# Target one-hots of nine adjacency blocks made on ScalarE, and the slot prefill issued between two weight quarters

## The chip, the cores and the metric

The kernel runs on one core of a Trainium2 chip. The metric is the device time of one execution in microseconds. The kernel before took 1701.6 us (median of 3 runs, 1701.02 to 1704.04).

## The reference, cut to what matters

```python
xn = layernorm(x)                               # 1250 rows x 1024
x  = x + gnn(xn, edges) + performer_attention(xn)
x  = x + mixture_of_experts(layernorm(x))       # 8 experts, the best 2 of each row

def gnn(x, edges, W, b):                        # 20000 edges, dst sorted, and a self edge per node
    h = x @ W.T + b
    deg = count of each row in edges
    norm = deg[row]**-0.5 * deg[col]**-0.5
    return segment_sum(norm[:, None] * h[col], row)
```

The change touches the graph part alone, and a fill of a scratch tensor of the expert part.

## The kernel before

The 1250 rows are padded to 1280, in ten tiles of 128. The graph part builds the dense adjacency count matrix from one-hots. Its block `b` (128 targets by 1280 sources) is a sum over the edges whose target lies in those 128 nodes. The sorted edges come in groups of 128, two groups to a pair. For each pair and each half `p`, VectorE makes `ohd` (edge by target, 128x128: iota compared with the target number, L1024) and `ohs` (edge by source, 128x1280, L1026), and TensorE multiplies them in three matmuls (L1351) of 512, 512 and 256 columns into PSUM. How many pairs a block has is read at run time, so the engines each have a loop over the pairs of a block: `one_hots(b)` on VectorE (L1014 on), `graph_block(b)` on TensorE (L1334 on). Each starts with three register loads from `rngi`. `ohs` and `ohd` hold two pairs. VectorE waits for `oh_free`, TensorE for `oh_ready`, both against a value worked out from the loop's counter.

The ten blocks are set between the 40 tiles of the product h = xn @ W.T: block 0 stands before the transposes of xn, block 1 to 9 stand before tiles 3, 7, 10, 14, 17, 21, 24, 28 and 31 (`BREAKS`). A tile is 24 matmuls of 256 columns (L1389 to L1391). The weights come in four quarters of eight slabs. SP loads a slab into a ring of four (L417), ScalarE rounds it (`high_quarter`, L794), and GpSimd takes the rest (`low_quarter`, L629), which frees its place in the ring: slab i is issued once the rest of slab i-4 was taken.

ScalarE's order is written out by hand: layernorm sums, `high_quarter(0)`, `keep_block(0)`, 20 copies of transposed xn, `high_quarter(1)`, and then the 40 tiles' copies out of PSUM (L824) with `keep_block(b)` (L801) ahead of the copy of tile `BREAKS[b-1]`, and the last two `high_quarter` ahead of the copies of tiles 11 and 22. The h tiles take turns in two PSUM banks: TensorE begins tile i once tile i-2 was copied out. A block needs the PSUM of block b-2 to have been copied.

Later the blocks are applied to h (L1401, 20 steps `u` of ten fp32 matmuls, two records each). For each step SP loads a tile `xrow` (`load_x`, L442), GpSimd adds a bias to it (L663), VectorE adds the product (L1056), and SP stores it (`store_y`, L446); there are three `xrow` buffers, and `load_x(u)` waits until the store of step u-3 has landed. At u = 10, ahead of `store_y(10)`, SP issues the loads of two attention weights and then the prefill of `slot_y` (L466): four copies from DRAM to DRAM of 1280, 1280, 1280 and 640 rows of 4 KB. The expert part waits for it much later (`slots_filled`).

Of the kernel before, what the change touches and what calls it, by code (L numbers as in the profile page):

```python
# [8 lines left out]
P = 128  # L9
N, D = 1250, 1024  # L10
TT = -(-N // P)
NP = TT * P
LAST = N - (TT - 1) * P
KT = D // P
# [7 lines left out]
PAIRS = -(-EDGES // PAIR) + 1  # L22

MAXT = (2 * N + 2 * (P - 1)) // P + 1 + 2 * (E - 2) + 1
# [8 lines left out]
BREAKS = (3, 7, 10, 14, 17, 21, 24, 28, 31)  # L33
# [6 lines left out]
ALU = mybir.AluOpType  # L40
ACT = mybir.ActivationFunctionType
# [3 lines left out]
BF16 = mybir.dt.bfloat16  # L45
# [3 lines left out]
ds = bass.ds  # L49
# [3 lines left out]
def gps_layer(nc, x, dst_pairs, src_cols, dst_cols, wg, bg, wq, bq, wk, bk, wv, bv, wo, bo, orf,  # L53
              gate_w, gate_b, expert_w, expert_b, out):
    x2n_half = [nc.dram_tensor(f"x2n_half{c}", [NP, CW], F32, kind="Internal").ap() for c in range(NC)]
    slot_y = nc.dram_tensor("slot_y", [MAXT * P, D], F32, kind="Internal").ap()
# [3 lines left out]
    with ctx:  # L60
        def sem(name):
            return ctx.enter_context(nc.semaphore(name))

        def keep(name, shape, dt, where=ctx):
            return where.enter_context(nc.sbuf_tensor(name, shape, dt))
# [21 lines left out]
        iota = keep("iota", [P, NP], F16, s1)  # L87
        sc = keep("sc", [P, 2 * PAIRS], F32, s1)
        dc = keep("dc", [P, 2 * PAIRS], F32, s1)
# [26 lines left out]
        pb = ExitStack()  # L116
# [10 lines left out]
        pb = ExitStack()  # L127
        sci = keep("sci", [P, 2 * PAIRS], I32, pb)
        dci = keep("dci", [P, 2 * PAIRS], I32, pb)
# [17 lines left out]
        pb = ExitStack()  # L147
# [3 lines left out]
        ohd = keep("ohd", [P, 4, P], BF16, pb)  # L151
# [3 lines left out]
        dscr = keep("dscr", [P, P], F32, pb)  # L155
        rngi = keep("rngi", [1, 4, TT], I32, pb)
        spill = keep("spill", [P, 2, QW], F32, pb)
        pb.close()
        hraw = keep("hraw", [P, KT, P], F32, pa)
        hw = keep("hw", [P, 3, 2, KT, P], F32R, pa)  # L160
        pb = ExitStack()
# [82 lines left out]

        s_edges = [sem(f"s_edges{i}") for i in range(3)]
        s_x = [sem(f"s_x{t}") for t in range(TT)]
        s_bias = [sem(f"s_bias{i}") for i in range(10)]
        s_const = sem("s_const")
        s_apart = {e.engine: sem(f"s_apart{n}") for n, e in enumerate((nc.scalar, nc.gpsimd, nc.tensor))}
        s_cst2 = sem("s_cst2")  # L250
# [3 lines left out]
        s_rng = sem("s_rng")  # L254
        oh_ready = sem("oh_ready")
        oh_free = sem("oh_free")
        at_done = sem("at_done")
        at_evac = sem("at_evac")
        ln_a = sem("ln_a")
        s_degacc = sem("s_degacc")  # L260
        s_deg = sem("s_deg")
        s_degcol = sem("s_degcol")
        s_dis = sem("s_dis")
# [74 lines left out]
        slots_filled = sem("slots_filled")  # L338
# [66 lines left out]
        def _(sp):  # L405
# [6 lines left out]
                sp.dma_start(biasT[:, i, :], b).then_inc(s_bias[i], 16)  # L412
            for i in range(NQ * KT):
                q, k = i // KT, i % KT
                if i >= 4:
                    sp.wait_ge(w_ready, i - 3)
                sp.dma_start(raw_g[:, i % 4, :], wg[q // 2, k, :, (q % 2) * QW:(q % 2 + 1) * QW]).then_inc(w_raw[i % 4], 16)  # L417
# [41 lines left out]
            for u in range(NC * TT):  # L459
                if u == TT:  # L460
                    for i, w in ((1, wv), (2, wq)):
                        sp.wait_ge(a_w, START + i)
                        sp.dma_start(hraw[:, :, :], w[0]).then_inc(a_raw, 16)
                    for r0 in range(0, MAXT * P, NP):
                        n = min(NP, MAXT * P - r0)
                        sp.dma_start(slot_y[r0:r0 + n, :], x[0:n, :]).then_inc(slots_filled, 16)  # L466
                store_y(u)
                if u == TT - 3:
                    sp.wait_ge(xb_ready, TT)
                    sp.dma_start(bob[:, :], bo[:, CW:D].broadcast_to([P, CW])).then_inc(s_bias[4], 16)  # L470
                if u + 3 < NC * TT:
                    load_x(u + 3)
# [92 lines left out]
            for t in range(TT):  # L565
                n = LAST if t == TT - 1 else P
# [208 lines left out]
        def _(act):  # L775
            a = nc.scalar
# [11 lines left out]
            def high_quarter(q):  # L788
                for k in range(KT):
                    i = KT * q + k  # L790
                    act.wait_ge(w_raw[i % 4], 16 * (i // 4 + 1))
                    if q >= 2:
                        act.wait_ge(tile_done, TT * (q - 1))
                    a.activation(wqh[q % 2][:, k, :], raw_g[:, i % 4, :], ACT.Copy).then_inc(w_high, 1)  # L794

            def keep_block(b):
# [3 lines left out]
                    act.wait_ge(w_ready, NQ * KT)  # L800
                a.activation(AT[:, b, :], PB[:, 1536 * (b % 2):1536 * (b % 2) + NP], ACT.Copy).then_inc(at_evac, 1)  # L801

            high_quarter(0)
            keep_block(0)
            for i in range(2 * TT):
# [4 lines left out]
            high_quarter(1)  # L810
            for i in range(TILES):
                q, t = i // TT, i % TT
                if i in BREAKS:
                    keep_block(BREAKS.index(i) + 1)
                if i in (11, 22):
                    high_quarter(2 + i // 22)
                act.wait_ge(tile_done, i + 1)
                if i < SPILL:
                    to = h0[:, t, (q % 2) * QW:(q % 2 + 1) * QW]
                else:  # L820
                    to = spill[:, i % 2, :]
                    if i >= SPILL + 2:
                        act.wait_ge(h_stored[i % 2], 16 * ((i - SPILL) // 2))
                a.activation(to, bank(7 - i % 2, QW), ACT.Copy).then_inc(tile_evac, 1)  # L824
# [152 lines left out]
        def _(dve):  # L977
            v = nc.vector
            chain = [0]

            def link(ins):

                chain[0] += 1
                ins.then_inc(s_dchain, 1)
                dve.wait_ge(s_dchain, chain[0])
# [4 lines left out]
            dve.wait_ge(s_edges[1], 16)  # L990
            dve.wait_ge(s_edges[2], 16)
            link(v.tensor_copy(sc[:, :], sci[:, :]))
            link(v.tensor_copy(dc[:, :], dci[:, :]))

            link(v.tensor_reduce(dmin[:, :], dpf[:, :], AX.X, ALU.min))
            link(v.tensor_reduce(dmax[:, :], dpf[:, :], AX.X, ALU.max))
# [17 lines left out]
            def one_hots(b):  # L1014
                first = dve.value_load(rngi[0:1, 0, b:b + 1], min_val=0, max_val=PAIRS - 1)
                count = dve.value_load(rngi[0:1, 1, b:b + 1], min_val=1, max_val=PAIRS)
                begin = dve.value_load(rngi[0:1, 3, b:b + 1], min_val=0, max_val=PAIRS * TT)
                with dve.Fori(0, count) as i:
                    at = nc.s_assert_within(first + i, 0, PAIRS - 1, skip_runtime_bounds_check_because="first + count is at most PAIRS")
                    side = dve.snap((begin + i) & 1)  # L1020
                    for p in range(2):
                        col = 2 * at + p
                        dve.wait_ge(oh_free, 2 * (begin + i) + p + 1)
                        v.tensor_scalar(ohd[:, ds(2 * side + p, 1), :].rearrange("p a n -> p (a n)"),  # L1024
                                        iota[:, b * P:(b + 1) * P], dc[:, ds(col, 1)], None, ALU.is_equal)
                        v.tensor_scalar(ohs[:, ds(2 * side + p, 1), :].rearrange("p a n -> p (a n)"), iota[:, :],  # L1026
                                        sc[:, ds(col, 1)], None, ALU.is_equal).then_inc(oh_ready, 1)

# [155 lines left out]
            for t in range(TT):  # L1184
                p = t % 2
# [145 lines left out]
        def _(pe):  # L1331
# [3 lines left out]
            def graph_block(b):  # L1335
                s = b % 2
                first = pe.value_load(rngi[0:1, 0, b:b + 1], min_val=0, max_val=PAIRS - 1)
                count = pe.value_load(rngi[0:1, 1, b:b + 1], min_val=1, max_val=PAIRS)
                begin = pe.value_load(rngi[0:1, 3, b:b + 1], min_val=0, max_val=PAIRS * TT)
                pe.wait_ge(at_evac, b + 1)  # L1340

                for c0, n in CHUNKS:
                    mm(PB[:, 1536 * s + c0:1536 * s + c0 + n], zero[:, :], iota[:, c0:c0 + n],
                       start=True, stop=False, skip_group_check=True)
                mm(PB[:, 1536 * s + P * b:1536 * s + P * b + P], eye[:, :], eye[:, :], start=False, stop=False, skip_group_check=True)
                with pe.Fori(0, count) as i:
                    side = pe.snap((begin + i) & 1)
                    for p in range(2):
                        pe.wait_ge(oh_ready, 2 * (begin + i) + p + 1)
                        for c0, n in CHUNKS:  # L1350
                            ins = mm(PB[:, 1536 * s + c0:1536 * s + c0 + n],  # L1351
                                     ohd[:, ds(2 * side + p, 1), :].rearrange("p a n -> p (a n)"),
                                     ohs[:, ds(2 * side + p, 1), c0:c0 + n].rearrange("p a n -> p (a n)"),
                                     start=False, stop=False, skip_group_check=True)
                        ins.then_inc(oh_free, 1)

                for c0, n in CHUNKS:
                    ins = mm(PB[:, 1536 * s + c0:1536 * s + c0 + 2], zero[:, :], iota[:, 0:2],
                             start=False, stop=True, skip_group_check=True)
                ins.then_inc(at_done, 1)  # L1360

            graph_block(0)
            for i in range(2 * TT):
# [4 lines left out]
                for q in range(4):  # L1368
                    k = 4 * (i % 2) + q
                    ins = nc.tensor.transpose(bank(3 + i % 4)[:, q * P:(q + 1) * P], xn_tile(t)[:, k * P:(k + 1) * P], ident[:, :])  # L1370
                ins.then_inc(xt_done, 1)
            pe.wait_ge(xt_low, 2 * TT)
            for i in range(TILES):
# [3 lines left out]
                if i == DEG_AT:  # L1377
                    pe.wait_ge(s_pchain, TT + 1)
                    pe.wait_ge(at_evac, TT + 1)
                    for c0, n in CHUNKS:  # L1380
                        ins = mm(PB[:, c0:c0 + n], ones[:, :], degacc[:, c0:c0 + n], start=True, stop=True)
# [297 lines left out]
```

## Time and profile before

| | us |
|---|---|
| median of the runs | 1701.6 |
| the profiled execution, its own time | 1704.1 |
| its span | 1702.0 |
| TensorE busy | 1491.4 (88%) |
| VectorE busy | 754.2 (44%) |
| ScalarE busy | 438.2 (26%) |
| GpSimd busy | 347.0 (20%) |
| mean granted TensorE clock | 0.95 |

All times in the views are microseconds from the start of the span. "PE" is TensorE's matmuls, "PEld" its weight loads, "DVE" VectorE, "ACT" ScalarE, "POOL" GpSimd, "SPq" the queue of SyncE. A "q" behind an engine's name marks an instruction of its sequencer (register work, branches). "idle before" is the time that the engine stood still ahead of an instruction, with what the profile takes to have ended it; "issue" means that the profile shows nothing that it waited for.

### The profile page before, as it was taken

To read this page: it belongs to the slowest core of one execution; us is meant where nothing else is said; L and a number is where in the kernel's file an instruction comes from. 1 tells how busy PE (TensorE), PEld (TensorE's weight loads), DVE (VectorE), ACT (ScalarE), POOL (GpSimd) and SP (SyncE) were. 2 spreads that over 40 slices of the span, in tenths; PEclk is the share of its full clock that TensorE was granted. 3 is DMA by queue.
4 is the path that set the end of the run, shared out by engine and by line. 5 is a ranking of instruction groups with operands and counts; after the bars stand their busy time and mean duration, and the time that the engine had idled before them with its cause. 6 is when DMAs were issued, how large, how long until landed. Compare 5 with 4: busy or idle time off the path is not lost.

```text
span 1702.0 us, 25127 instructions
## 1 busy us (share of the span) xinstructions
PE 1491.4 (88%) x7987; PEld 1180.0 (69%) x8051; DVE 754.2 (44%) x1413; ACT 438.2 (26%) x727; POOL 347.0 (20%) x330
## 2 busy tenths in 40 slices
PE   4787888999388999999999999999799679999990
PEld 1466676644136888888888888888688568888870
DVE  6856544220003445454444444434545424454436
ACT  6311111110001323232333232323223202332320
POOL 5612121121021101111110101000404311111233
PEclk9999999999789999999999999999899679999995
DMA  3100011315921000000000000000433515566648
GB/s 142 34 16 16 10 34 35 143 62 189 315 87 41 26 13 25 12 25 12 25 18 19 25 12 25 0 0 1 141 108 110 200 50 194 207 221 251 237 166 293
DMA packets 54830, 150.64 MB, mean 89 GB/s; under 512 B 7130, under 2 KB 14250, under 8 KB 54480
## 3 DMA queue, kind: packets, MB, share of 16 engines
q1 hardware_dynamic: 48096, 127.20, 21.2%
q0 software_dynamic: 6688, 22.83, 4.3%
q8 instruction: 28, 0.46, 0.1%
q14 instruction: 18, 0.15, 0.0%
HBM read 119.72 MB, written 48.64 MB: 99 GB/s over the span
## 4 chain that ended last, share of the span: by engine, by line
PE 75%; DVE 8%; issue 5%; another core or an unknown queue 3%; ACT 2%; DMA 2%; POOL 2%; DVEq 1%; SPq 0%; ACTq 0%; POOLq 0%
PE PB L1401 8%; PE PB L1430 6%; PE PB L1432 6%; PE PB L1431 6%; PE PB L1606 5%; PE PB L1607 5%; PE PB L1609 5%; PE PB L1489 4%; PE PB L1351 3%; PE PB L1466 3%; PE PB L1389 2%; PE PB L1390 2%; PE PB L1391 2%; PE PB L1412 2%
## 5 line engine op out<-in xcount | busy, mean ns | idle before, releaser
L1430 PE MATMUL PB<-xh,hw 128*128 128x512 f32 (+1 forms) x576 | 207.0, 359 | 4.9 <-POOL orfl L687 4.9
L1401 PE MATMUL PB<-h,AT 128*128 128x512 f32 x400 | 175.1, 600 | 35.2 <-DVE xrow L1056 34.1
L1431 PE MATMUL PB<-xl,hw 128*128 128x512 f32 (+1 forms) x576 | 205.1, 356 | 0.0
L1432 PE MATMUL PB<-xh,hw 128*128 128x512 f32 (+1 forms) x576 | 205.0, 356 | 0.0
L1401 PEld LDWEIGHTS PB<-h,AT 128*128 128x128 f32 x400 | 76.9, 193 | 132.8 <-issue 96.0
L1606 PE MATMUL PB<-mwh,mth 128*128 128x512 f32 x368 | 149.2, 405 | 1.3 <-issue 1.3
L1607 PE MATMUL PB<-mwl,mth 128*128 128x512 f32 x368 | 144.7, 393 | 0.0
L1351 PE MATMUL PB<-ohs,ohd 128*128 x471 | 104.7, 344 | 42.2 <-DVE ohs L1026 28.1
L868 ACT ACTIVATE qf<-PB,biasT 128x512 f32<-128x512 f32 (+1 forms) x48 | 29.6, 617 | 406.0 <-PE PB L1432 346.4
L656 POOL CAST hw<-hraw 128x1024 fp32r<-128x1024 f32 x24 | 25.9, 1079 | 490.6 <-PE PB L1432 482.2
L1430 PEld LDWEIGHTS PB<-xh,hw 128*128 128x128 f32 x576 | 109.6, 190 | 20.7 <-POOL orfl L687 5.7
L1432 PEld LDWEIGHTS PB<-xh,hw 128*128 128x128 f32 x576 | 109.5, 190 | 15.6
L1431 PEld LDWEIGHTS PB<-xl,hw 128*128 128x128 f32 x576 | 109.6, 190 | 15.0
L1351 PEld LDWEIGHTS PB<-ohs,ohd 128*128 x534 | 51.4, 97 | 94.4 <-issue 76.2
L1609 PE MATMUL PB<-mwh,mtl 128*128 128x512 f32 x368 | 114.3, 392 | 0.0
L1024 DVE TENSOR_SCALAR ohd<-iota,dc 128x128 f16 x178 | 70.7, 397 | 93.5 <-PE PB L1351 82.1
L1026 DVE TENSOR_SCALAR ohs<-iota,sc 128x1280 f16 x178 | 108.0, 606 | 0.0
L1056 DVE SCALAR_TENSOR_TENSOR xrow<-PB,dis,xrow 128x512 f32<-128x512 f32 x20 | 15.0, 750 | 198.2 <-PE PB L1401 144.7
L1389 PE MATMUL PB<-wqh,xh 128*128 128x256 f32 x320 | 92.9, 290 | 3.6 <-ACT h L824 1.9
L1390 PE MATMUL PB<-wql,xh 128*128 128x256 f32 x320 | 92.0, 288 | 0.0
L1391 PE MATMUL PB<-wqh,xl 128*128 128x256 f32 x320 | 91.8, 287 | 0.0
L1265 DVE TENSOR_TENSOR mtl<-PB,mth 128x512 fp32r<-128x512 f32 x48 | 33.1, 689 | 129.0 <-ACT mth L956 124.9
(227 smaller groups left out, 2902.9 us busy)
## 6 DMA issues: line engine op xcount, KB each, us to landing
mraw<-expert_w SPq DMA_DIRECT2D x64, 512.0 KB, 8.1
slot_y<-ybuf SPq DMA_DIRECT2D x46, 256.0 KB, 3.4
xrow<-x SPq DMA_DIRECT2D x20, 256.0 KB, 3.0
y_scratch<-xrow SPq DMA_DIRECT2D x20, 256.0 KB, 2.0
yrow<-y_scratch SPq DMA_DIRECT2D x20, 256.0 KB, 2.8
x2n_half<-xhat SPq DMA_DIRECT2D x20, 256.0 KB, 2.5
out<-x SPq DMA_DIRECT2D x9, 512.0 KB
AT<-wg SPq DMA_DIRECT2D x32, 128.0 KB, 2.2
```

The costliest lines, as they stand in the source:

```text
L1026: v.tensor_scalar(ohs[:, ds(2 * side + p, 1), :].rearrange("p a n -> p (a n)"), iota[:, :], sc[:, ds(col, 1)], None, ALU.is_equal).then_in ...
L1351: ins = mm(PB[:, 1536 * s + c0:1536 * s + c0 + n], ohd[:, ds(2 * side + p, 1), :].rearrange("p a n -> p (a n)"), ohs[:, ds(2 * side + p, 1 ...
L1389: mm(o, xh[:, k, at], wqh[q % 2][:, k, :], start=(k == 0), stop=False)
L1390: mm(o, xh[:, k, at], wql[q % 2][:, k, :], start=False, stop=False)
L1391: ins = mm(o, xl[:, k, at], wqh[q % 2][:, k, :], start=False, stop=(k == KT - 1))
L1401: ins = mm(bank(4 + u % 2), AT[:, b, t * P:(t + 1) * P], hh[c][:, b, :], start=(b == 0), stop=(b == TT - 1))
L1430: mm(bank(i, n), hw[:, wi, 0, k, :], xh[:, k, c0:c0 + n], start=(k == 0), stop=False)
L1431: mm(bank(i, n), hw[:, wi, 0, k, :], xl[:, k, c0:c0 + n], start=False, stop=False)
L1432: ins = mm(bank(i, n), hw[:, wi, 1, k, :], xh[:, k, c0:c0 + n], start=False, stop=(k == KT - 1))
L1606: mm(y[c], mth[:, k, :], mwh[par][:, k, c * CW:(c + 1) * CW], start=(k == 0), stop=False)
L1607: mm(y[c], mth[:, k, :], mwl[par][:, k, c * CW:(c + 1) * CW], start=False, stop=False)
L1609: ins = mm(y[c], mtl[:, k, :], mwh[par][:, k, c * CW:(c + 1) * CW], start=False, stop=(k == KT - 1))
```

## The change

For blocks 1 to 9 VectorE no longer makes `ohd`. ScalarE makes it in a loop of its own, `target_hots(b)`, which it enters ahead of the copy of tile `BREAKS[b-1] - 1`. Per pair it squares iota minus target for both halves (two instructions of 128x128 into the new buffer `apart2`), waits for them, waits until both halves of the side are free, and writes the positive part of one minus the square (128x256) to `ohd`. The loop has three waits, and its own three register loads. For all ten blocks TensorE waits for `ohd_ready` besides `oh_ready` ahead of each half. In block 0 VectorE still makes `ohd`, as a sum compared with zero, since `dc` now holds the targets negated. The prefill is issued between slabs 7 and 8 of the h weights.

```diff
@@ SP
             for i in range(NQ * KT):
                 q, k = i // KT, i % KT
+                if i == KT:
+
+                    for r0 in range(0, MAXT * P, NP):
+                        n = min(NP, MAXT * P - r0)
+                        sp.dma_start(slot_y[r0:r0 + n, :], x[0:n, :]).then_inc(slots_filled, 16)
                 if i >= 4:
                     sp.wait_ge(w_ready, i - 3)
...
                         sp.dma_start(hraw[:, :, :], w[0]).then_inc(a_raw, 16)
-                    for r0 in range(0, MAXT * P, NP):
-                        n = min(NP, MAXT * P - r0)
-                        sp.dma_start(slot_y[r0:r0 + n, :], x[0:n, :]).then_inc(slots_filled, 16)
                 store_y(u)
@@ ScalarE
+            def target_hots(b):
+                first = act.value_load(rngi[0:1, 0, b:b + 1], min_val=0, max_val=PAIRS - 1)
+                count = act.value_load(rngi[0:1, 1, b:b + 1], min_val=1, max_val=PAIRS)
+                begin = act.value_load(rngi[0:1, 3, b:b + 1], min_val=0, max_val=PAIRS * TT)
+                with act.Fori(0, count) as i:
...
+                    side = act.snap((begin + i) & 1)
+
+                    act.wait_ge(ohd_ready, 2 * (begin + i))
+                    for p in range(2):
+                        ins = a.activation(apart2[:, p, :], iota[:, b * P:(b + 1) * P], ACT.Square, bias=dc[:, ds(2 * at + p, 1)])
+                    ins.then_inc(ohd_ready, 1)
+                    act.wait_ge(ohd_ready, 2 * (begin + i) + 1)
+                    act.wait_ge(oh_free, 2 * (begin + i) + 2)
+                    a.activation(ohd[:, ds(2 * side, 2), :], apart2[:, :, :], ACT.Relu, bias=1.0, scale=-1.0).then_inc(ohd_ready, 1)
...
             for i in range(TILES):
                 q, t = i // TT, i % TT
+                if i + 1 in BREAKS:
+                    target_hots(BREAKS.index(i + 1) + 1)
                 if i in BREAKS:
                     keep_block(BREAKS.index(i) + 1)
@@ VectorE
-            link(v.tensor_copy(dc[:, :], dci[:, :]))
+            link(v.tensor_scalar(dc[:, :], dci[:, :], -1.0, None, ALU.mult))
...
                         dve.wait_ge(oh_free, 2 * (begin + i) + p + 1)
-                        v.tensor_scalar(ohd[:, ds(2 * side + p, 1), :].rearrange("p a n -> p (a n)"),
-                                        iota[:, b * P:(b + 1) * P], dc[:, ds(col, 1)], None, ALU.is_equal)
+                        if b == 0:
+                            v.tensor_scalar(ohd[:, ds(2 * side + p, 1), :].rearrange("p a n -> p (a n)"),
+                                            iota[:, 0:P], dc[:, ds(col, 1)], 0.0, ALU.add, ALU.is_equal).then_inc(ohd_ready, 1)
@@ TensorE
                     for p in range(2):
                         pe.wait_ge(oh_ready, 2 * (begin + i) + p + 1)
+                        pe.wait_ge(ohd_ready, 2 * (begin + i) + (p + 1 if b == 0 else 2))
                         for c0, n in CHUNKS:
```

## Rows read from the trace of the kernel before

**Rows 1.** Waits, 81 to 292 us: us in total, times, longest.

```profile
PEld PB L1351 <- issue: 49.9, 108, 0.9
...
PE PB L1351 <- DVE ohs L1026: 20.8, 34, 0.6
```

**Rows 2.** Timeline of weight loads in block 1: start, length, idle before.

```profile
92.56 0.91 PEld L1351 LDWEIGHTS PB<-ohs,ohd 128*128 x6
94.03 0.40 PEld L1351 LDWEIGHTS PB<-ohs,ohd 128*128 x3 [0.56 <-issue]
94.65 0.37 PEld L1351 LDWEIGHTS PB<-ohs,ohd 128*128 x3 [0.22 <-issue]
95.77 0.37 PEld L1351 LDWEIGHTS PB<-ohs,ohd 128*128 x3 [0.75 <-issue]
...
109.38 0.37 PEld L1351 LDWEIGHTS PB<-ohs,ohd 128*128 x3 [0.70 <-issue]
```

**Rows 3.** Timeline of VectorE around block 1.

```profile
87.77 0.54 DVE L1026 TENSOR_SCALAR ohs<-iota,sc 128x1280 f16 x1
...
94.55 0.55 DVE L1026 TENSOR_SCALAR ohs<-iota,sc 128x1280 f16 x1
...
110.47 0.25 DVE L1024 TENSOR_SCALAR ohd<-iota,dc 128x128 f16 x1 [1.98 <-PE PB L1351]
```

**Rows 4.** Lines L1351 and L1346: ns least/median/most, first and last start.

```profile
L1351 PEldq FUSED_REGOPS  x534: 46/46/88, 21.1 to 282.9; - x178
...
L1346 PEldq COMPARE_BRANCH  x89: 76/208/237, 22.4 to 283.1; - x89
```

**Rows 5.** Groups of PEld, 92 to 284 us: count, busy us, mean ns.

```profile
L1351 PEld LDWEIGHTS PB<-ohs,ohd 128*128 x378 | 35.9, 96 | 63.1 <-issue 49.9
```

**Rows 6.** Timeline of SP's queue around both places of the prefill.

```profile
58.34 2.87 SPq L417 DMA_DIRECT2D AT<-wg  x4
...
409.81 3.82 SPq L466 DMA_DIRECT2D slot_y<-x  x4
...
470.17 0.34 SPq L442 DMA_DIRECT2D xrow<-x  x1
```

**Rows 7.** The same prefill's issues, line L466.

```profile
DMA to landing us min/median/max: 19.9/43.3/57.7
```

**Rows 8.** Timeline of TensorE at 475 us, and two pieces of the chain.

```profile
475.86 6.61 PE L1401 MATMUL PB<-h,AT 128*128 128x512 f32 x8 [34.06 <-DVE xrow L1056]
...
312.81 84.72 PE PB L1401 x197
...
475.86 46.11 PE PB L1401 x100
```

**Rows 9.** Windows: us, busy and count of PE, PEld, DVE, ACT, POOL, clock, DMA.

```profile
92.00:123.00 31.00, 25.00 (x164) 18.72 (x175) 17.45 (x44) 3.16 (x6) 3.31 (x1) 1.00 0.00 1
442.00:475.00 33.00, 0.00 (x0) 0.00 (x0) 0.00 (x0) 0.00 (x0) 1.31 (x2) 0.53 0.79 264
475.00:480.00 5.00, 4.14 (x5) 1.85 (x6) 1.07 (x2) 0.00 (x0) 4.49 (x3) 0.50 0.52 143
```

**Rows 10.** Timeline of ScalarE at the second weight quarter.

```profile
80.66 1.32 ACT L794 ACTIVATE wqh<-AT 128x256 fp32r<-128x256 f32 x4
...
86.70 0.37 ACT L824 ACTIVATE h<-PB 128x256 f32<-128x256 f32 x1
89.33 0.38 ACT L824 ACTIVATE h<-PB 128x256 f32<-128x256 f32 x1 [2.26 <-PE PB L1391]
```

**Rows 11.** Groups of ScalarE, 0 to 34 us.

```profile
L785 ACT ACTIVATE AT<-xn_low,negmean 128x1024 f32<-128x1024 f32 x5 | 5.7, 1147 | 0.2
...
L781 ACT ACTIVATE AT<-xn_low 128x1024 f32<-128x1024 f32 x5 | 5.3, 1056 | 4.0 <-DMA xn_low<-x 3.7
L783 ACT ACTIVATE negmean<-sums 128x1 f32<-128x1 f32 x10 | 2.0, 203 | 0.3
L781 ACT ACT_TABLE_LOAD x1 | 1.3, 1283 | 0.7 <-PEq L1670 0.7
```

More of the change, by code:

```diff
@@ L157, in gps_layer @@
         spill = keep("spill", [P, 2, QW], F32, pb)
+        apart2 = keep("apart2", [P, 2, P], BF16, pb)
         pb.close()
@@ L246, in gps_layer @@
         s_x = [sem(f"s_x{t}") for t in range(TT)]
-        s_bias = [sem(f"s_bias{i}") for i in range(10)]
+        s_bias = [sem(f"s_bias{i}") for i in range(7)]
         s_const = sem("s_const")
@@ L256, in gps_layer @@
         oh_free = sem("oh_free")
+        ohd_ready = sem("ohd_ready")
         at_done = sem("at_done")
@@ L259, in gps_layer @@
         ln_a = sem("ln_a")
-        s_degacc = sem("s_degacc")
         s_deg = sem("s_deg")
@@ L801, in keep_block @@
                 a.activation(AT[:, b, :], PB[:, 1536 * (b % 2):1536 * (b % 2) + NP], ACT.Copy).then_inc(at_evac, 1)
+            def target_hots(b):
[3 more added lines that the diff above has]
+                with act.Fori(0, count) as i:
+                    at = nc.s_assert_within(first + i, 0, PAIRS - 1, skip_runtime_bounds_check_because="first + count is at most PAIRS")
+                    side = act.snap((begin + i) & 1)
[6 more added lines that the diff above has]
+                    a.activation(ohd[:, ds(2 * side, 2), :], apart2[:, :, :], ACT.Relu, bias=1.0, scale=-1.0).then_inc(ohd_ready, 1)
             high_quarter(0)
```

## The prediction

> **What bounds the kernel now.** TensorE is busy for 88% of the span, so I read the places where it isn't. First, the waits of the h stage: they blame VectorE's one-hots for 20.8 us of TensorE's idle time [rows 1], and 49.9 us of idle weight loads stand under "issue". Which of the two is it? I lay the two timelines side by side. In block 1 the first two pairs of one-hots are done at 87.77 + 0.54 = 88.3 [rows 3], long before TensorE comes, and still it starts pair 2 at 94.03, 1.47 us after pair 1 [rows 2]. Pair 3 is complete at 94.55 + 0.55 = 95.10, and its first weight load comes at 95.77. From pair 1 at 92.56 to pair 11 at 109.38 is 16.82 us, 1.68 us a pair. So the hots are ready by two thirds of a microsecond where they are tightest here, and the weight load, which follows the wait, is late all the same. What fills the time is TensorE's sequencer: six register instructions a pair at L1351 alone, of 46 ns in the median, and a branch of 208 ns [rows 4]. The gap around the branch is 0.75 us, the gap between the halves 0.22 us [rows 2]. The blame in [rows 1] comes from matching the last semaphore event, not from a hold-up.
>
> Second, one large hole: TensorE stands still for 34.06 us up to 475.86 [rows 8]. SP issues the prefill at 409.81, and its next load, which needs a small store issued behind the prefill to have landed, leaves at 470.17 [rows 6], with the DMA engines 79% busy [rows 9]. The prefill itself ends 57.7 us after its last issue [rows 7]. The xrow loads were queued behind it.
>
> **The change part by part.**
>
> The old hole goes: -34.1 us. Behind it the clock was 0.50, the lower level of 1.2 GHz [rows 9], and the 100 matmuls from there took 46.11 us, where at the rate of the 197 before (84.72/197 = 0.430 us) they take 43.0 [rows 8]: -3.1 us more. Together -37.2. Next in line there is nothing late: a store and a load of a tile need a few microseconds, and a step takes 8.6 (20 records by 0.430).
>
> The prefill comes back early, ahead of slab 8. Slabs 4 to 7 are issued from 58.34 to 61.2 [rows 6], and the prefill behind them. From the prefill's first issue to the landing of a small transfer behind it were 470.17 - 409.81 = 60.4 us, so slabs 8 to 11 land at about 61.2 + 60.4 = 121.6. ScalarE takes them in `high_quarter(1)`, which stands ahead of the copy of tile 0 in its order. From its first slab to the end of that copy were 86.70 + 0.37 - 80.66 = 6.4 us [rows 10], four slabs of it going round the ring. So TensorE, which has tiles 0 and 1 done and needs tile 0's bank, starts tile 2 at 128.0. Before it started it at 89.3, when tile 1 was done [rows 10]. That is +38.7, and as it stands still as long as in the old hole, I add the same +3.1 for the clock: +41.8. What SP, GpSimd and VectorE do meanwhile waits for the same slabs or runs ahead, and costs nothing. Bounds: with the landing alone (57.7 from the last issue, that is 59.7 from the first) and no clock loss +38.0, with a landing 2 us later than taken +43.8. Moving the prefill is then worth +4.6 net, between +0.8 and +6.6.
>
> The skill bears on this. The store behind the prefill waited for it on one queue [rows 6]. The Trainium skill (DMA: Bandwidth & Descriptors, Queues, rings and completion order) says that each DMA engine takes descriptors in ring order, though completion isn't in order for the whole queue. By its ring order slabs 8 to 11 wait, as in the sum; by its second half alone a slab might overtake, which is my second rival.
>
> TensorE's loop grows by a wait and its value for each half. No row shows this wait. The nearest rows are its own register instructions, 46 ns, and the whole gap between the halves, 0.22 us, which holds one wait, its value and more [rows 2, 4]. So 0.09 to 0.44 us a pair; I take 0.25, near the middle, for about one instruction with the pause behind it in each half. There are 378/6 = 63 pairs in blocks 1 to 9 [rows 5] and 534/6 - 63 = 26 in block 0 [rows 4]. Block 0's 26 x 0.25 = 6.5 us vanish in the new hole, which ends by the DMA's clock; without that cover they count.
>
> ScalarE's loop now has to keep pace with 1.68 + 0.25 = 1.93 us. An instruction of one column takes 0.203 us, one of 1024 1.056, so 0.83 ns a column, and a bias from memory adds 1.147 - 1.056 = 0.09 [rows 11]. A square of 128 columns is 0.40, the positive part of 256 columns 0.42 to 0.51. Two squares and the last one, which must wait for them, are some 1.2 us one behind the other. Two of the three waits are for its own work, and each restarts address arithmetic from a register. I price each at one of TensorE's two gaps, 0.22 to 0.75 us [rows 2]: 1.6 to 2.7 us a round. The pair is then as long as the slower loop, 1.8 to 2.7; I take 2.05, a little over TensorE's own 1.93, as a two-pair buffer between two loops of like length loses some. That is 63 x 0.37 = +23 us, between +6 (0.09) and +64 (1.02).
>
> ScalarE enters its loop late. It does so after the copy of tile `BREAKS[b-1] - 2`. From the end of that tile to the first weight load of block 1 were 92.56 - 89.33 = 3.2 us [rows 2, 10], one more tile and the block's zeroing. Its three register loads cost what they cost VectorE between two blocks, 1.98 us [rows 3], and the first round 1.6 to 2.7. So the first `ohd` is there after 3.6 to 4.7 us: TensorE is held for 0.4 to 1.5 us, I take 1.0, nine times: +9 (between 0, if part of a round is no hand-over, and +14).
>
> VectorE loses 126 `ohd`: nothing, its hots were early. ScalarE's copy of a tile now stands behind the block's hots, but TensorE needs it only a tile after the block: nothing. `keep_block` keeps its place.
>
> Sum: -37.2 + 41.8 + 23 + 9 = +36.6 us. Against the profiled execution's 1704.1 that is 1740.7. It stands 2.5 above the median of the runs, so I forecast 1738.
>
> **The rivals.**
>
> 1. The waits view is right and TensorE does wait for VectorE. Then the shorter VectorE loop gives back the 20.8 us of [rows 1], and with the move's +4.6 the time is 1685. For it: the view. Against it: pair 2 in block 1, with its hots 5.7 us old. It decides if TensorE's loop at the same instructions can run under 1.68 us a pair. Chance 0.07.
>
> 2. The second quarter is not held up, as the slabs slip between the prefill's packets. Then -37.2 stands alone against +23, +9 and now block 0's 6.5: 1703, no change, or a little faster if the loops cost their lower bounds. Against it: the store and load behind the old prefill had exactly this chance and took 60.4 us. Chance 0.08, half of it within 0.2%.
>
> 3. The clock falls in the blocks. The six matmuls of a pair fill some two thirds of 1.68 us at a granted clock of 1.00 [rows 9], and less of a longer pair. If the clock falls to 0.5 there, each block's end costs what the old hole's did, 9 x 3.1 = +28: 1766. A slower ScalarE round (2.5 us) gives the same. Chance 0.13.
>
> 4. ScalarE swaps function tables. One load is in the trace, 1.283 us [rows 11], though Copy, Square and Exp are all used; the positive part is new. Two loads a pair would be 63 x 2.57 = +162 us: 1900. The Trainium skill (ScalarE: Activation LUTs, Table sets) has relu in every set, which speaks against it; no row shows it. Chance 0.02.
>
> **How the numbers follow.** The forecast has 0.70. Its own bounds are 0.8 + 6 + 0 = +7 and 6.6 + 64 + 14 = +85, or 1708 and 1786; all upper bounds at once are unlikely, as a round of 2.7 us takes the dearest gap twice. From 1708 to 1770 lies nearly all of it and rival 3; rivals 1 and 4 and most of 2 are left out. A measurement of this kernel can tell about 0.2%, 3.4 us. Faster by more: rival 1 and part of rival 2, 0.10. Within: the rest of rival 2 and a sliver of the forecast, 0.05. Slower: 0.85.
>
> **What would show it.** In the profile after: SP's issues of slot_y at 61 us, ScalarE's `wqh` waiting for DMA until some 121 us, TensorE idle for about 32 to 39 us ahead of tile 2, no idle time at 475 in the L1401 stage. The weight loads of a block 1.9 to 2.2 us a pair apart, in block 0 too (there up to 1.9, with VectorE's hots). TensorE's first load of each block 1 us late on `ohd`. I am wrong if pairs come closer than 1.68 us, or if slab 8 lands before 100 us; and right for the wrong reason if the blocks are as short as before and the new hole is much longer than 39 us.

## The result, and the profile after

The changed kernel took 1717.5 us (median of 4 runs, 1716.2 to 1718.9), beside 1702.8 for the kernel before: 1.0087 times as long, 95% interval 1.0069 to 1.0104, or +14.8 us. The forecast was +36.6. The direction was right, and the forecast was more than twice what came.

The profiled execution has a span of 1715.7 us, 13.7 more than before. First the queue of SP and the timeline of ScalarE (start, length, what, and idle before), which answer to [rows 6, 10]:

```profile
55.78 2.88 SPq L423 DMA_DIRECT2D AT<-wg  x4
58.70 2.96 SPq L420 DMA_DIRECT2D slot_y<-x  x4
61.70 62.60 SPq L423 DMA_DIRECT2D AT<-wg  x12
```

```profile
117.08 1.47 ACT L797 ACTIVATE wqh<-AT 128x256 fp32r<-128x256 f32 x4 [32.93 <-DMA AT<-wg]
...
122.87 0.64 ACT L845 ACTIVATE h<-PB 128x256 f32<-128x256 f32 x2
124.67 0.69 ACT L816 ACTIVATE apart<-iota,dc 128x128 bf16<-128x128 f16 x2 [1.16 <-issue]
125.65 0.42 ACT L820 ACTIVATE ohd<-apart 128x256 bf16 x1 [0.29 <-ACT apart L816]
126.21 0.69 ACT L816 ACTIVATE apart<-iota,dc 128x128 bf16<-128x128 f16 x2
127.18 0.42 ACT L820 ACTIVATE ohd<-apart 128x256 bf16 x1 [0.28 <-ACT apart L816]
```

Slab 8 landed at 117.1, and only when all eight slabs had been taken did ScalarE go on to the copy of tile 0 (122.87). The timeline of TensorE shows the new hole, and two groups of the page show that the old one is gone (L1424 is the L1401 of before, whose hole was 34.06 us [rows 8]):

```profile
123.29 0.58 PE L1412 MATMUL PB<-wqh,xh 128*128 128x256 f32 x1 [32.09 <-ACT h L845]
```

```profile
L1424 PE MATMUL PB<-h,AT 128*128 128x512 f32 x400 | 171.9, 592 | 1.2 <-ACT h L851 1.2
...
L1412 PE MATMUL PB<-wqh,xh 128*128 128x256 f32 x320 | 92.7, 290 | 35.3 <-ACT h L845 33.6
```

And the windows of the hole and of tile 2, which runs at a granted clock of 0.53, close to the lower level of 1.2 GHz, as the L1401 stage did after the old hole [rows 9] (columns as there):

```profile
92.00:123.00 31.00, 0.00 (x0) 0.00 (x0) 0.00 (x0) 3.17 (x9) 4.64 (x7) 0.53 0.80 264
123.00:128.30 5.30, 5.01 (x24) 5.00 (x24) 0.00 (x0) 3.29 (x10) 0.95 (x2) 0.53 0.29 86
```

Last, the weight loads of block 2, the answer to [rows 2]. From one pair to the next are 1.82 us, and the gap between the halves is 0.24 and the gap around the branch 0.80 (before 0.22 and 0.75):

```profile
159.04 0.10 PEld L1367 LDWEIGHTS PB<-eye 128*128 128x128 bf16 x1
159.54 0.37 PEld L1374 LDWEIGHTS PB<-ohs,ohd 128*128 x3 [0.40 <-issue]
160.15 0.38 PEld L1374 LDWEIGHTS PB<-ohs,ohd 128*128 x3 [0.24 <-issue]
161.33 0.37 PEld L1374 LDWEIGHTS PB<-ohs,ohd 128*128 x3 [0.80 <-issue]
161.98 0.37 PEld L1374 LDWEIGHTS PB<-ohs,ohd 128*128 x3 [0.29 <-issue]
163.15 0.41 PEld L1374 LDWEIGHTS PB<-ohs,ohd 128*128 x3 [0.80 <-issue]
```

Laid along the work of TensorE, the 13.7 us come out like this (starts of the weight loads in both traces):

| stretch | before | after | difference |
|---|---|---|---|
| start of tile 2 | 89.0 | 123.3 | +34.3 |
| tile 2, at the low clock | 2.8 | 4.8 | +2.0 |
| block 1, from the tile before to the tile behind | 18.84 | 18.88 | 0.0 |
| blocks 2 to 6, 8 and 9, together | 80.58 | 90.22 | +9.6 |
| block 7 | 8.91 | 14.70 | +5.8 |
| what is left up to the L1401 stage | | | -1.8 |
| the L1401 stage | 208.35 | 171.10 | -37.2 |
| all behind it | 1180.9 | 1182.0 | +1.0 |

The -1.8 is at tiles 12 and 13, and most of it is the clock's: in the trace of before the granted clock was 0.62 during tile 13, where it is 1.00 after (209.5 to 212.5 us), and the tile takes 1.5 us more:

```profile
170.50:175.00 4.50, 4.45 (x24) 4.43 (x24) 0.00 (x0) 0.27 (x1) 0.54 (x1) 0.62 0.26 87
```

What set the clock apart there is open. Block 1 didn't grow since TensorE's sequencer had run ahead during the slow tile 2: its first twelve weight loads stand back to back.

```profile
128.89 1.99 PEld L1374 LDWEIGHTS PB<-ohs,ohd 128*128 x12
```

In e2 below, with the same hots and tile 2 at the full clock, block 1 takes 20.9 us. So block 1 gave back the 2.0 us that tile 2 had lost. The last row isn't told apart from noise: in the profiled executions of all kernels here what lies behind the L1401 stage is between 1176 and 1185 us.

### The profile page after: what moved, and what is told of

Same layout as the page of the kernel before. It is cut to its first block, busy times and chain, and to the rows that moved or that the text cites. A ratio compares the mean times of both kernels' runs of the same rounds, so it can differ in the third digit from the quotient of the medians.

```text
span 1715.7 us, 25836 instructions
## 1 busy us (share of the span) xinstructions
PE 1489.2 (87%) x7987; PEld 1176.9 (69%) x8051; DVE 708.4 (41%) x1287; ACT 507.5 (30%) x916; POOL 344.3 (20%) x330
## 4 chain that ended last, share of the span: by engine, by line
PE 76%; DVE 6%; ACT 5%; issue 5%; DMA 2%; another core or an unknown queue 2%; POOL 2%; DVEq 1%; ACTq 1%; POOLq 0%; SPq 0%
PE PB L1424 10%; PE PB L1453 6%; PE PB L1455 6%; PE PB L1454 6%; PE PB L1629 5%; PE PB L1630 5%; PE PB L1632 5%; PE PB L1512 4%; PE PB L1374 4%; PE PB L1489 3%; PE PB L1435 2%; PE PB L1437 2%; PE PB L1436 2%; PE PB L1412 2%
## 5 line engine op out<-in xcount | busy, mean ns | idle before, releaser
L1424 PE MATMUL PB<-h,AT 128*128 128x512 f32 x400 | 171.9, 592 | 1.2 <-ACT h L851 1.2
L1048 DVE TENSOR_SCALAR ohs<-iota,sc 128x1280 f16 x178 | 96.9, 573 | 178.3 <-PE PB L1374 161.9
L1424 PEld LDWEIGHTS PB<-h,AT 128*128 128x128 f32 x400 | 75.9, 190 | 96.5 <-issue 94.6
L977 ACT ACTIVATE mth<-PB 128x512 fp32r<-128x512 f32 x48 | 28.8, 599 | 231.6 <-PE PB L1615 215.6
L1412 PEld LDWEIGHTS PB<-wqh,xh 128*128 128x128 f32 x320 | 62.4, 195 | 36.0 <-ACT h L845 34.0
## 6 DMA issues: line engine op xcount, KB each, us to landing
AT<-wg SPq DMA_DIRECT2D x32, 128.0 KB, 2.2
```

Source lines behind the costliest of these rows:

```text
L1412: mm(o, xh[:, k, at], wqh[q % 2][:, k, :], start=(k == 0), stop=False)
L1424: ins = mm(bank(4 + u % 2), AT[:, b, t * P:(t + 1) * P], hh[c][:, b, :], start=(b == 0), stop=(b == TT - 1))
```

## The experiments

My theory A: the two places of the prefill cost about the same, and the rest is TensorE's sequencer, which pays for each added wait. The rivals: B, TensorE waits for VectorE's hots as the waits view said; C, the longer pair is ScalarE's doing. Each time is set against runs of the kernel before that were taken beside it (medians 1700.9 us for e1 to e4, 1702.1 for e5 to e8, 1699.8 for e9 to e11); the differences in us are the ratio's.

**e1, the prefill moved alone.**

```diff
+                if i == KT:
+                    ... the four copies to slot_y
...
-                    ... the four copies to slot_y, at u == TT
                 store_y(u)
```

> Only the prefill is moved. Theory A (the move is a near exchange of two holes, the hots cost the rest): the hole at 475 us goes (-37 us), tile 2 starts at 117 to 122 us instead of 89 (+28 to +33) plus 2 to 4 us for the clock and block 0 as before, so -5 to +3 us against before. Rival B (the move costs all of the +14.7 us, and the hots nothing): +12 to +15 us.

Measured: 1701.8 us, 1.0004 times before (0.9995 to 1.0013), +0.7 us. TensorE's timeline has the exchange:

```profile
124.53 0.58 PE L1391 MATMUL PB<-wqh,xh 128*128 128x256 f32 x1 [36.88 <-ACT h L826]
```

The move is worth nothing either way. The forecast had +4.6 for it, between +0.8 and +6.6; the interval is -0.9 to +2.2 us, so the value lies outside it and only the low end of the bounds inside.

**e2, the hots alone.** The changed kernel with the prefill put back in its old place.

> Only the hots are changed, the prefill stays in its old place. Theory A: eight blocks longer by 1.1 to 1.8 us and block 7 by 5.8, block 0 longer by 3 to 4 us as there is no hole to hide it: +17 to +21 us against before. Rival B: -3 to +3 us.

Measured: 1720.8 us, 1.0113 (1.0098 to 1.0128), +19.2 us. All of the loss is in the hots, and more than all of the +14.8: block 0 now counts. Its last pair starts at 70.4 instead of 66.5 us, which the hole of the changed kernel hides, and blocks 1 to 9 are 17.5 us longer together. The L1401 stage starts 19.4 us later than before (332.2 against 312.8).

**e3, the second wait alone.**

```diff
-                                        iota[:, b * P:(b + 1) * P], dc[:, ds(col, 1)], None, ALU.is_equal)
+                                        iota[:, b * P:(b + 1) * P], dc[:, ds(col, 1)], None, ALU.is_equal).then_inc(ohd_ready, 1)
...
                         pe.wait_ge(oh_ready, 2 * (begin + i) + p + 1)
+                        pe.wait_ge(ohd_ready, 2 * (begin + i) + p + 1)
```

> VectorE makes all hots as before and counts the target ones on a semaphore of their own; TensorE has the second wait before each half. Theory A (TensorE's sequencer sets the pace of the pair, each added wait is paid in full): 1.82 us a pair instead of 1.68, 89 pairs x 0.14 = +12 us, -0.5 to +1.5 us beside it. Rival C (the pair got longer because ScalarE's hots come late or because it and VectorE disturb each other, not through the wait): 0 to +3 us, 1.68 us a pair.

Measured: 1715.2 us, 1.0087 (1.0074 to 1.0100), +14.8 us, with ScalarE out of it. That is above the 12 expected: the pair is even longer than in the changed kernel, 1.91 us where I had put 1.82 (weight loads of block 2, timeline of e3):

```profile
129.51 0.37 PEld L1353 LDWEIGHTS PB<-ohs,ohd 128*128 x3
130.16 0.37 PEld L1353 LDWEIGHTS PB<-ohs,ohd 128*128 x3 [0.28 <-issue]
131.39 0.37 PEld L1353 LDWEIGHTS PB<-ohs,ohd 128*128 x3 [0.86 <-issue]
132.08 0.37 PEld L1353 LDWEIGHTS PB<-ohs,ohd 128*128 x3 [0.33 <-issue]
133.29 0.37 PEld L1353 LDWEIGHTS PB<-ohs,ohd 128*128 x3 [0.84 <-issue]
```

What was added can be seen by line in the sequencer's records: first e3's line of the wait (L1351), then the changed kernel's (L1372).

```profile
L1351 PEldq EVENT_SEMAPHORE  x178: 51/51/51, 20.3 to 299.8; - x178
```

```profile
L1372 PEldq EVENT_SEMAPHORE  x115: 51/51/51, 19.9 to 332.2; - x115
L1372 PEldq ALU_OP  x63: 36/36/36, 126.9 to 331.5; - x63
```

And this is the register instruction for the value of the other wait, the one for `oh_ready`, in the changed kernel; before there were 89 of them, one a pair (L1349).

```profile
L1371 PEldq ALU_OP  x26: 32/32/32, 21.0 to 70.1; - x26
```

In e3 each of the 178 halves got a semaphore instruction of 51 ns; with the pause behind it that is (1.91 - 1.68)/2 = 0.115 us. The changed kernel has such an instruction in block 0 (52) and in the second half of each later pair (63), and in their first half a register instruction of 36 ns. In blocks 1 to 9 the second half's two waits have the value that the first half's new wait has, and the register instruction of L1371, one a pair before, is left in block 0 alone (26). That gives part of it back: 0.14 us a pair. Rival C falls: the wait alone makes the pair longer. The time doesn't follow from the pairs in full: in e3's trace the blocks 1 to 9 are 15.0 us longer and tile 2 starts 4.3 us later, and the L1401 stage starts 17.4 us later than before; why only 14.8 are left of it isn't located.

**e4, VectorE without the target hots of blocks 1 to 9.** In them TensorE multiplies what block 0 left in the buffer, so their adjacency counts are left out.

```diff
+                        if b == 0:
                             v.tensor_scalar(ohd[:, ds(2 * side + p, 1), :].rearrange("p a n -> p (a n)"),
```

> VectorE makes target hots in block 0 alone and nobody makes them in blocks 1 to 9, where TensorE multiplies what block 0 left in the buffer; the adjacency counts of those blocks are left out. No wait is added. Theory A (VectorE was ahead of TensorE): 1.68 us a pair as before, -1 to +1 us. Rival B (TensorE waited for VectorE, as the waits view says): up to 20.8 us less, 1.35 to 1.5 us a pair.

Measured: 1702.8 us, 1.0011 (0.9999 to 1.0022), +1.9 us. With 126 instructions less on VectorE the pair is as long as before:

```profile
123.47 0.37 PEld L1352 LDWEIGHTS PB<-ohs,ohd 128*128 x3 [0.60 <-issue]
...
125.17 0.37 PEld L1352 LDWEIGHTS PB<-ohs,ohd 128*128 x3 [0.70 <-issue]
```

Rival B falls, and with it the 20.8 us that the waits view held against VectorE: with nobody making the target hots TensorE is no earlier.

**e5, one wait for the target hots a pair** (the changed kernel, blocks 1 to 9).

```diff
+                        if b == 0 or p == 0:
                             pe.wait_ge(ohd_ready, 2 * (begin + i) + (p + 1 if b == 0 else 2))
```

> The changed kernel, but in blocks 1 to 9 TensorE waits for the target hots once a pair, ahead of the first half. Theory A (each register-valued wait costs TensorE's sequencer 0.02 to 0.11 us and is paid in full): 1.70 to 1.80 us a pair instead of 1.82, which is 1 to 7 us less than the changed kernel (1711 to 1716). Rival C (ScalarE's hand-over sets the pair): 1.82 us a pair, 1717 us.

Measured: 1711.9 us, 1.0051 (1.0033 to 1.0070), against 1.0087 with both. The pair is 1.70 us, though ScalarE makes the hots as before: ScalarE can keep pace with 1.70.

```profile
160.04 0.89 PEld L1375 LDWEIGHTS PB<-ohs,ohd 128*128 x6 [0.40 <-issue]
161.77 0.88 PEld L1375 LDWEIGHTS PB<-ohs,ohd 128*128 x6 [0.85 <-issue]
163.48 0.89 PEld L1375 LDWEIGHTS PB<-ohs,ohd 128*128 x6 [0.83 <-issue]
```

**e6, block 7 one tile later.** In the changed kernel block 7 begins with a wait of 4.81 us (weight loads, timeline):

```profile
282.26 0.26 PEld L1374 LDWEIGHTS PB<-ohs,ohd 128*128 x2 [4.81 <-issue]
```

and ScalarE's timeline has the reason, the weight quarter right ahead of its loop:

```profile
271.62 1.33 ACT L797 ACTIVATE wqh<-AT 128x256 fp32r<-128x256 f32 x4
275.54 0.42 ACT L797 ACTIVATE wqh<-AT 128x256 fp32r<-128x256 f32 x1 [2.59 <-DMA AT<-wg]
...
280.53 0.69 ACT L816 ACTIVATE apart<-iota,dc 128x128 bf16<-128x128 f16 x2 [1.74 <-issue]
```

```diff
-BREAKS = (3, 7, 10, 14, 17, 21, 24, 28, 31)
+BREAKS = (3, 7, 10, 14, 17, 21, 25, 28, 31)
```

> The changed kernel, but block 7 stands ahead of tile 25 instead of 24, so that ScalarE's third weight quarter (ahead of tile 22's copy) is not just ahead of its loop for block 7. Theory A (block 7 is entered 4.4 us later than the others since ScalarE is in the weight quarter): entry 1.2 to 1.4 us instead of 5.6, 3.5 to 5 us less than the changed kernel (1712 to 1714). Rival (block 7 is late for another reason): entry 5.6 us, 1717 us.

Measured: 1713.9 us, 1.0069 (1.0053 to 1.0086). The interval is too wide to tell this time from the changed kernel's, but the trace isn't: block 7 takes 9.8 us instead of 14.7, and its first load comes 0.39 us after the last weight load of the zeroing, as in the other blocks:

```profile
283.94 0.37 PEld L1374 LDWEIGHTS PB<-ohs,ohd 128*128 x3 [0.39 <-issue]
```

**e7 and e8, the prefill in seven pieces in the attention loop**, with VectorE's hots (e7) and with ScalarE's (e8).

```diff
             with sp.Fori(1, KT) as j:
+                sp.dma_start(slot_y[ds((j - 1) * (MAXT * P // 7), MAXT * P // 7), :], x[0:MAXT * P // 7, :]).then_inc(slots_filled, 16)
                 for i, w in enumerate((wk, wv, wq)):
...
-            sp.wait_ge(slots_filled, 16 * -(-MAXT * P // NP))
+            sp.wait_ge(slots_filled, 16 * 7)
```

> VectorE's hots as before; the prefill in seven pieces of 640 rows, one in each round of SP's loop over the attention weights, where the DMA engines are nearly idle. Theory A (both places of the prefill held the queue that TensorE needed, and nothing else was wrong with it): the 34 us hole and its clock go and no other comes, -36 to -38 us against before (1663 to 1666). Rival (a piece of some 9 us delays a head's weights, or the store of the expert part meets it): -20 to -35 us.

> The same prefill with the changed kernel's hots on ScalarE. Theory A (the two parts add up, but for block 0 whose 4 us the early hole hid): 19 us above the run with the same prefill and VectorE's hots (1682 to 1686). Rival (the hots pay once nothing else holds TensorE): equal or below it.

Measured: e7 1667.4 us, 0.9791 (0.9770 to 0.9812), -35.6 us, a little short of the 36 to 38; e8 1682.8 us, 0.9897 (0.9876 to 0.9917). From 440 to 475 us, where the old hole was, e7's TensorE has no gap, and in the attention stage it is busy for 556 of 580 us with the DMA engines at 0.13:

```profile
440.00:475.00 35.00, 35.00 (x83) 15.57 (x82) 3.16 (x5) 0.00 (x0) 3.79 (x3) 1.00 0.15 52
520.00:1100.00 580.00, 556.12 (x3469) 485.74 (x3468) 278.41 (x537) 196.40 (x347) 70.37 (x39) 1.00 0.13 44
```

The medians of e8 and e7 are 15.4 us apart, less than the 19 expected from the sum of the parts; the start of the L1401 stage is 20.2 us apart in their traces (330.5 and 310.3). By the ratios it is 18 us, with intervals of 3.5 us on either side of each. So the hots cost about the same when nothing else holds TensorE. e7 both moves the prefill and splits it; which of the two does it wasn't tried apart.

**e9, the early prefill on ScalarE's queue**, with VectorE's hots.

```diff
             high_quarter(0)
+            for r0 in range(0, MAXT * P, NP):
+                n = min(NP, MAXT * P - r0)
+                act.dma_start(slot_y[r0:r0 + n, :], x[0:n, :]).then_inc(slots_filled, 16)
             keep_block(0)
```

> VectorE's hots as before; the prefill early, but issued from ScalarE's own queue, ahead of the copy of block 0. Theory A (slab 8 was held since it stood behind the prefill on SP's queue, not since the DMA engines were full): slabs 8 to 11 land within a few us of their issue, tile 2 starts at about 89 to 93 us, -33 to -38 us against before (1664 to 1669). Rival (the prefill keeps the DMA engines so busy that the slabs crawl on any queue): the hole of 30 us or more stays and the time is that of before.

Measured: 1701.4 us, 1.0006 (0.9991 to 1.0021). Theory A was wrong here. The slabs have a queue of their own, and each one that is issued behind the start of the prefill is late. First the issues (SP's queue in two windows, 60.6 to 62.02 us and 62.02 to 66, and ScalarE's queue between them):

```profile
60.71 1.30 SPq L417 DMA_DIRECT2D AT<-wg  x2
```

```profile
62.03 2.74 ACTq L803 DMA_DIRECT2D slot_y<-x  x4
```

```profile
62.77 1.01 SPq L417 DMA_DIRECT2D AT<-wg  x2
```

Slabs 8 and 9 were issued ahead of the prefill. Slabs 10 and 11 were issued 0.7 and 1.4 us behind its first piece and are taken at 90.21 and 112.96, and the other four at 120.93, when the prefill has ended (its last piece is issued at 64.0 and lands 56.7 us later). ScalarE's timeline, and the windows around the hole:

```profile
81.83 0.71 ACT L791 ACTIVATE wqh<-AT 128x256 fp32r<-128x256 f32 x2
90.21 0.42 ACT L791 ACTIVATE wqh<-AT 128x256 fp32r<-128x256 f32 x1 [7.67 <-DMA AT<-wg]
112.96 0.42 ACT L791 ACTIVATE wqh<-AT 128x256 fp32r<-128x256 f32 x1 [22.33 <-DMA AT<-wg]
120.93 1.47 ACT L791 ACTIVATE wqh<-AT 128x256 fp32r<-128x256 f32 x4 [7.56 <-DMA AT<-wg]
```

```profile
60.00:90.00 30.00, 24.14 (x158) 17.18 (x156) 21.82 (x44) 14.61 (x26) 7.47 (x7) 0.94 0.99 335
90.00:120.00 30.00, 0.00 (x0) 0.00 (x0) 0.00 (x0) 0.83 (x2) 1.44 (x2) 0.52 0.93 312
```

**e10 and e11, one wait a pair for VectorE's hots**, in the kernel before (e10) and together with e7's prefill (e11).

```diff
-                        pe.wait_ge(oh_ready, 2 * (begin + i) + p + 1)
+                        if p == 0:
+                            pe.wait_ge(oh_ready, 2 * (begin + i) + 2)
```

> The kernel before, with TensorE waiting once a pair, for both halves, ahead of the first. This is the opposite of the added wait. Theory A (TensorE's sequencer sets the pair's length): one register instruction less, 1.59 us a pair instead of 1.68, 63 pairs x 0.09 and some of block 0's 26, -5 to -9 us against before. Rival B (TensorE waits for VectorE): waiting for the second half earlier makes the pair longer, 0 to +20 us.

> Prefill in seven pieces inside the attention loop, VectorE's hots, and one wait a pair on TensorE. Theory A: both gains add up, 5 to 9 us below the run with the spread prefill alone (1657 to 1662). Rival: no gain beside it.

Measured: e10 1694.6 us, 0.9972 (0.9963 to 0.9981), -4.8 us, a little less than expected; e11 1656.4 us, 0.9751 (0.9737 to 0.9765), the fastest kernel of this study, 43 us below the one before. The pair falls to 1.6 us (weight loads of block 2 in e10):

```profile
125.38 0.91 PEld L1352 LDWEIGHTS PB<-ohs,ohd 128*128 x6
126.78 0.92 PEld L1352 LDWEIGHTS PB<-ohs,ohd 128*128 x6 [0.48 <-issue]
128.40 0.91 PEld L1352 LDWEIGHTS PB<-ohs,ohd 128*128 x6 [0.70 <-issue]
```

Blocks 1 to 9 are 4.7 us shorter together, but tile 2 starts 3.6 us later: block 0 begins 1.0 us later and is 2.5 us longer. There VectorE's own pace is some 1.7 us a pair (four pairs from 42.92 to 49.81 us in its timeline), about TensorE's, so I take it that the hots come just in time and the wait for both halves is a real one; no run shows that by itself. Tile 13 is 1.5 us shorter, at the full clock. So the L1401 stage starts 2.7 us earlier; the rest of the -4.8 isn't located. e11 is just below the 1657 to 1662 expected.

## Why the prediction was right and wrong

**What bounds the pair** was right. TensorE's sequencer sets it: e4 takes work from VectorE and nothing moves, e3 adds a wait and it grows by 0.23 us a pair, e10 takes one away and it shrinks by 0.09.

**The old hole** was right: -37.2 forecast, -37.2 measured in the L1401 stage.

**The new hole** was 5.5 us too dear: tile 2 started at 123.3, not 128.0, and lost 2.0 us to the clock, not 3.1: 36.3 instead of 41.8. (Block 1 gave these 2.0 us back, which the prediction had no term for.) Slabs 4 to 7 were issued 2.6 us earlier, and slab 8 was taken 58.4 us after the prefill's first issue instead of 60.4. The first differs from kernel to kernel (57.1 us in e1, 54.5 in e2, 58.3 before), and I didn't settle what sets it. As in the prediction, block 0's growth vanished in the hole; e2 shows it uncovered, 4.3 us from its first weight load to its last where 6.5 were forecast. The reason given, the order of SP's queue, can't be all of it: e9 takes the queue away and the hole stays. There the DMA engines are 0.99 and 0.93 busy, and the small loads beside the prefill wait. The rule of the Trainium skill that I weighed (DMA: Bandwidth & Descriptors, Queues, rings and completion order), ring order on each engine, neither helped nor hurt: the sum rested on the row. My second rival, that slabs slip between, didn't occur: slab 8 was taken at 117.1. Even on a queue of its own only slab 10 came well ahead of the prefill's end (90.2 in e9), and that was worth nothing, as ScalarE takes all eight before the copy that TensorE needs.

**The longer pair** was the mis-sized term: +23 us forecast, of which 0.37 us a pair, and 0.14 a pair measured. Of the 0.37 I had 0.25 for TensorE's instructions: that is near the 0.23 of e3, but the values that the halves share left 0.14. And I had 0.12 for ScalarE's pace, where there was nothing. The step that failed is the size of this term, first the shared value and then ScalarE's round: "some 1.2 us one behind the other" plus a hand-over of 0.22 to 0.75 us for each of two waits. The two squares overlap (0.69 us for both), the third instruction takes 0.42, and the hand-overs are 0.28 and 0.14: a round of 1.53 us, below the least of the 1.6 to 2.7 that I gave, and below TensorE's 1.82. e5, at 1.70 us a pair, shows that ScalarE didn't hold TensorE. TensorE's gaps were the wrong rows for ScalarE's hand-overs.

**The late entry** came out near in sum by luck: +9 forecast, of 1.0 us in each block, and 7.6 measured. Measured are 0 to 0.6 us in eight blocks (0.4 in block 2, where the load follows the zeroing by 0.50 instead of 0.11 us) and 4.8 in block 7. From the end of a copy to the first target hots are 125.65 + 0.42 - 123.51 = 2.6 us (123.51 is 122.87 + 0.64), not 3.6 to 4.7, for the register loads, which do take some 2 us, begin at 122.56 while the copies still run. Block 7 was the place that I passed over: the prediction put one price on all nine entries, yet `high_quarter(3)` stands two tiles ahead of block 7, and ends only when GpSimd and the DMA are through. e6 removes it.

Together: 5.5 too much in the hole, and in the blocks 15.4 measured against 32. Rivals 1 and 4 didn't occur: the pairs don't fall below 1.68 us, and there is no second table load. Of rival 3 a little is true, for another reason than the one given. The clock is 1.00 in eight of the nine blocks, but in block 7, behind its wait of 4.81 us, it fell for some 3 us:

```profile
282.30:285.00 2.70, 2.10 (x6) 1.12 (x9) 0.72 (x2) 1.78 (x6) 0.00 (x0) 0.50 0.03 6
```

The first pair there takes 2.15 us (282.26 to 284.41) instead of 1.82. In e6, without the wait, the clock is 1.00 all through block 7.

## What to carry to other kernels

Before work is moved to another engine to relieve a loop, look at which instruction follows the wait: if the weight load comes late though its operands are long there, the loop's own register work is the bound, and a new wait makes it longer. A long copy between DRAM tensors belongs where no small load is needed soon (e7, where it was also split); another queue didn't help (e9). When a loop is put into an engine's hand-written order, read what stands ahead of each of its places, not of one.

## What the runs showed of the hardware

A semaphore wait whose value is in a register cost TensorE's sequencer 0.115 us in e3 (51 ns and a pause), and in this loop, which the sequencer bounds, it wasn't hidden: 1.91 us a pair against 1.68. The second queue surprised me: beside a prefill of 18.35 MB that kept the DMA engines at 0.99 and 335 GB/s, the first two slabs of 128 KB issued behind it took 27 and 49.5 us on a queue of their own, where the median is 2.2 (the first row is of all 32 slabs of e9, the second one of ScalarE's queue):

```profile
DMA to landing us min/median/max: 2.0/2.2/49.5
```

```profile
q10 hardware_dynamic: 368, 18.35, 3.2%
```

That fits the round robin between queues of which the Trainium skill tells (DMA: Bandwidth & Descriptors, Queues, rings and completion order), a packet at a time: the prefill's 18.35 MB went in 368 packets, 50 KB each on average. That the packets' size is the cause wasn't tried.
